# A transformer block with routed experts: the gated shared result and the residual move to ScalarE, x1 to the second sum, the offsets of the lists to TensorE

## The diff under test

- The gated shared result is made by ScalarE (two multiplications a pair of banks, with the gate as scale) and written over `xn2`, which is stored in `sum_a`; VectorE's multiply-add into x1 is gone. x1 itself is stored in `sum_b` instead of zeros.
- The residual `res` is made by ScalarE, a tile after each of four shared silus; GpSimd only makes its scale and bias. The next x is loaded when that is done.
- The offsets of the four token tiles are summed by TensorE in PSUM; the places of all four choices are found in one operation over 4x64 elements each instead of eight small ones. Routing is cut into parts between the front `hid` products. `counts` follows the fourth front product, not the third.
- The shared `hid` products stand between the scans, and two of them ahead of the first reciprocal.
- One Ln of a single column is issued before the squares of k.

```diff
@@ SyncE: stores
-                    sp.wait_ge(*pair_done.at(turn, "D1"))
+                    sp.wait_ge(*act_done.at(turn, "D1"))
                     sp.dma_start(sum_a[bass.ds((c - 1) * CHUNK, CHUNK), :].rearrange("(t p) d -> p t d", p=P),
-                                 x1[:, :, :]).then_inc(acc_out, 16)
+                                 xn2[:, :, :]).then_inc(acc_out, 16)
...
                 if turn.front:
+                    sp.wait_ge(*norm2.at(turn, "stats"))
                     sp.dma_start(sum_b[bass.ds(c * CHUNK, CHUNK), :].rearrange("(t p) d -> p t d", p=P),
-                                 padrow[:, 0:D].unsqueeze(1).to_broadcast([P, TT, D])).then_inc(zero_out, 16)
+                                 x1[:, :, :]).then_inc(x1_out, 16)
@@ TensorE: counts
-                    pe.matmul(scr[:, 1, 128:192], earlier[:, :], selb[:, :], start=True, stop=True)
-                    pe.matmul(scr[:, 1, 192:256], ones_b[:, :], selb[:, :], start=True, stop=True
-                              ).then_inc(*scr_full.did(turn, "count"))
+                    pe.matmul(scr[:, 1, 128:128 + (TT + 1) * E], earlier[:, :], selb[:, :], start=True, stop=False)
+                    for t in range(1, TT + 1):
+                        mm = pe.matmul(scr[:, 1, 128 + t * E:128 + (TT + 1) * E], ones_b[:, :], selb[:, 0:(TT + 1 - t) * E],
+                                       start=False, stop=t == TT)
+                    mm.then_inc(*scr_full.did(turn, "count"))
...
-                    front_up(0, 1, 2)
+                    front_up(0, 1, 2, 3)
                     if turn.shared:
                         counts()
-                    front_up(3, 4, 5, 6, 7)
+                    front_up(4, 5, 6, 7)
@@ ScalarE
+                def residual(*tiles):
...
+                    for t in tiles:
+                        i = nc.scalar.activation(res[:, t, :], xin[:, t, :], ACT.Identity, bias=sc1[:, 8, t:t + 1],
+                                                 scale=sc1[:, 7, t:t + 1])
...
                 def among_shared(n):
+                    if 1 <= n <= TT:
+                        residual(n - 1)
...
+                def gated(d):
+
+                    act.wait_ge(*pair_full.at(turn, f"D{d}"))
...
+                    for h in range(2):
+                        t = 2 * d + h
+                        i = nc.scalar.mul(xn2[:, t, :], ring[:, slot_of(turn, f"D{d}"), h, 0:D], sig[:, t:t + 1])
+                    i.then_inc(*act_done.did(turn, f"D{d}"))
...
                 if turn.shared:
                     hidden(turn, SHARED_UP, among_shared if turn.front else between)
+                if turn.shared:
+                    gated(0)
                 if turn.front:
                     for k in range(KD):
                         act.wait_ge(*mid.at(turn, f"y{k}"))
                         nc.scalar.copy(y_hi[:, k, :], kvsum[:, k, :]).then_inc(*rms_done.did(turn, f"yhi{k}"))
+                if turn.shared:
+                    gated(1)
+                if turn.front:
                     hidden(turn, FRONT_UP, between)
                 if turn.next:
                     turned(turn, "b")
                 if turn.next:
+
+                    nc.scalar.activation(log_one[:, :], eps_c[:, 0:1], ACT.Ln)
@@ VectorE
+            ROUTING = [(route_select,), (route_rank,), (), (), (route_slots,), (route_odds,), (route_shares,)]
...
-                    scans(wsum, ksb, wend, "wsum")
+                    scans(wsum, ksb, wend, "wsum", 0)
                     dve.wait_ge(*mid.at(turn, "wv"))
-                    shared_products(0)
-                    scans(kvsum, vsb, kvend, "kvsum")
-                    shared_products(1, 2)
+                    shared_products(1)
+                    scans(kvsum, vsb, kvend, "kvsum", 2)
+                    shared_products(3)
...
-                    shared_products(3)
+                    shared_products(4, 5)
+                    if turn.shared:
+                        shared_share()
                     dve.wait_ge(*mid.at(turn, "d"))
                     V.reciprocal(ksb[:, 0, :], qsb[:, 0, :]).then_inc(*mid.did(turn, "rec0"))
-                    shared_products(4, 5)
...
-                    for d in range(2):
-                        dve.wait_ge(*pair_full.at(turn, f"D{d}"))
-                        for h in range(2):
-                            t = 2 * d + h
-                            i = V.scalar_tensor_tensor(x1[:, t, :], ring[:, slot_of(turn, f"D{d}"), h, 0:D], sig[:, t:t + 1],
-                                                       x1[:, t, :], ALU.mult, ALU.add)
-                        i.then_inc(*pair_done.did(turn, f"D{d}"))
                 if turn.front and turn.next:
                     first_norm(turn, 0)
+                if turn.front and turn.shared:
+                    route_top(turn)
                 if turn.front:
                     for f in range(FT):
                         product(turn, f"S{f}")
-                        if turn.shared and f == 0:
-                            route_a(turn)
-                        if turn.shared and f == 3:
-                            route_b(turn)
+                        if turn.shared and f < len(ROUTING):
+                            for part in ROUTING[f]:
+                                part(turn)
@@ GpSimd
-                for t in range(TT):
-                    i = G.tensor_scalar(res[:, t, :], xin[:, t, :], sc1[:, 7, t:t + 1], sc1[:, 2, t:t + 1],
-                                        ALU.mult, ALU.subtract)
-                i.then_inc(*resid.did(turn, "res"))
+                G.tensor_scalar(sc1[:, 8, :], sc1[:, 2, :], -1.0, 0.0, ALU.mult, ALU.add).then_inc(*resid.did(turn, "less"))
```

More of the change, by code:

```diff
@@ L76 @@
 STEADY = CHUNKS - 2
-ROUTE = 11
+ROUTE = 9
 class Turn:
@@ L164, in build @@
         eps_c = sb("eps_c", [P, 1], F32)
+        log_one = sb("log_one", [P, 1], F32)
         filled = sb("filled", [P, E], F32)
@@ L204, in build @@
         mv1 = sb("mv1", [P, TT, 2], F32, dense)
-        sc1 = sb("sc1", [P, 8, TT], F32, dense)
+        sc1 = sb("sc1", [P, 9, TT], F32, dense)
         st2 = sb("st2", [P, TT, 6], F32, dense)
@@ L212, in build @@
         rsm = sb("rsm", [P, 4, TT], F32, dense)
-        selb = sb("selb", [P, TT * E], BF16, dense)
-        slot_f = sb("slot_f", [P, TT, TOPK], F32, dense)
+        selb = sb("selb", [P, (TT + 1) * E], BF16, dense)
+        slot_f = sb("slot_f", [P, TOPK, TT], F32, dense)
+        nth = sb("nth", [P, TOPK], F32, dense)
         slot_u = sb("slot_u", [P, TT * TOPK], U32, dense)
@@ L266, in build @@
         scr_full = Signal(sem("scr_full"), (), ["logit_t", "count"])
-        pair_done = Signal(sem("pair_done"), [*FRONT_UP, "W0", "W1"], ["x", *SHARED_UP, "D0", "D1"], ["b"],
-                           order=[e for e in FILLS if e not in ("stat", "k", "q", "v")])
+        pair_done = Signal(sem("pair_done"), [*FRONT_UP, "W0", "W1"], ["x", *SHARED_UP], ["b"],
+                           order=[e for e in FILLS if e not in ("stat", "D0", "D1", "k", "q", "v")])
         norm1 = Signal(sem("norm1"), (), (), ["stats", "aggr", "ve", "u0", "u1", "ue", "scale", "b"])
@@ L275, in build @@
         routed = Signal(sem("routed"), (), ["lg", "top", "less", "gt", "eq", "cgt", "need", "ceq", "ok", "tie", "sel", "selb",
-                                            "rank", "rsel", "off0", "off1", "off2", "off3", "off4", "slot",
-                                            *[f"{a}{k}" for k in range(TOPK) for a in ("m", "s")], "slotu",
+                                            "rank", "rsel", "slot", "filled", "place", "at", "slots", "slotu",
                                             "num", "den", "rec", "odds", "all", "inv", "share", "id", "token"])
@@ L280, in build @@
         x_top = Signal(sem("x_top"), (), ["hi0", "lo0", "hi1"])
-        act_done = Signal(sem("act_done"), ["stat"], (), ["k", "q", "v"])
+        act_done = Signal(sem("act_done"), ["stat"], ["D0", "D1"], ["k", "q", "v"])
         squares = Signal(sem("squares"), (), (), ["k", "q"])
@@ L292, in build @@
         pows = Signal(sem("pows"), ["n2"], (), ["n1a", "n1b"], order=["n1a", "n1b", "n2"])
-        resid = Signal(sem("resid"), (), (), ["rp", "nm", "res"])
+        resid = Signal(sem("resid"), (), (), ["rp", "nm", "less"])
+        res_done = Signal(sem("res_done"), ["res"])
         x_in = sem("x_in")
@@ L297, in build @@
         zero_out = sem("zero_out")
+        x1_out = sem("x1_out")
         pad_out = sem("pad_out")
@@ L430, in turn_ @@
                 if turn.front and turn.next:
-                    sp.wait_ge(*resid.before(turn, "res"))
+                    sp.wait_ge(*res_done.at(turn, "res"))
                     sp.dma_start(xin[:, :, :], x[bass.ds((c + 1) * CHUNK, CHUNK), :].rearrange("(t p) d -> p t d", p=P)
@@ L791, in between @@
                         upper_expert(n)
-                    if turn.front and turn.shared and n == 2:
+                    if turn.front and turn.shared and n == 1:
```

(85 more changed lines are left out.)

## The program it belongs to

```python
x = x + attn(layernorm(x))
x = x + ffn(layernorm(x))

def attn(x):                       # 256 -> 768, 256 -> 2048, 1024 -> 256
    q, k, v = split(rms(x) @ w_qkv.T)
    q = rms(q); k = rms(k); w = exp(k)
    y = sigmoid(q) * (cumsum(w * v) / (cumsum(w) + 1e-6))
    u, g = split(y @ w_swiglu.T)
    return x + u * silu(g) @ w_out.T

def ffn(x):                        # 16 experts of 176, the best 4 of a token; shared of 704
    probs = softmax(x @ gate_w.T)
    topk_w, topk_idx = top_k(probs, 4); topk_w /= topk_w.sum()
    shared = (silu_mul(x @ shared_gate_up.T) @ shared_down.T) * sigmoid(x @ gate_vec.T)
    return x + shared + sum_over_chosen_experts(expert(x) * topk_w)
```

## The kernel as it stood

| what | before |
|---|---|
| time, median of 3 | 1100.91 us (1095.85 to 1101.63) |
| time of the profiled execution | 1092.88 us |
| its span | 1091.1 us |
| granted TensorE clock, mean | 0.933 of full speed |
| PE busy | 899.3 us (82%) |
| DVE busy | 738.9 us (68%) |
| ACT busy | 485.2 us (44%) |
| POOL busy | 609.0 us (56%) |

### One profiled run, no edit

One profiled execution on the slowest core, in us unless ns is written; L12 is line 12 of the kernel. 1 busy time (PEld: TensorE's weight loads), 2 busy tenths in 40 slices (PEclk: granted clock), 3 DMA queues, 4 the chain that ended last, 5 costly groups with the idle time before them and its releaser, 6 DMA issues.

```text
span 1091.1 us, 20747 instructions
## 1 busy us (share of the span) xinstructions
PE 899.3 (82%) x5352; PEld 795.7 (73%) x5353; DVE 738.9 (68%) x1893; ACT 485.2 (44%) x1007; POOL 609.0 (56%) x479
## 2 busy tenths in 40 slices
PE   3189989889889889889889896619999999999930
PEld 2068768768778778768778775519998989989920
DVE  4764874974975965965965854966776767767623
ACT  3454524525435435335335332345655655655510
POOL 4044337637548548538538455635776777767740
PEclk9689999999999999989989998859999999999965
DMA  7930012012012102102102105485777877778769
GB/s 291 332 128 18 3 39 85 22 38 87 19 38 87 35 22 87 47 10 87 48 10 87 36 20 208 166 294 110 130 137 124 133 126 131 133 126 132 116 138 365
DMA packets 78481, 115.79 MB, mean 106 GB/s; under 512 B 8784, under 2 KB 66256, under 8 KB 78064
## 3 DMA queue, kind: packets, MB, share of 16 engines
q1 hardware_dynamic: 50368, 73.28, 20.8%
q0 software_dynamic: 26928, 37.90, 19.4%
q10 hardware_dynamic: 1152, 4.19, 0.9%
HBM read 59.51 MB, written 65.27 MB: 114 GB/s over the span
## 4 chain that ended last, share of the span: by engine, by line
PE 32%; issue 29%; POOL 23%; DVE 7%; DMA 5%; ACT 2%; SPq 1%; DVEq 0%; POOLq 0%; ACTq 0%
PE ring L503 19%; POOL listed L1414 9%; POOL hid_lo L1359 9%; PE scr L503 5%; POOL res L1407 3%; PE ring L660 3%; DMA part<-sum_b 2%; PE ring L677 1%; PE scr L692 1%; PE scr L693 1%; DMA sum_a<-ysb,put_now 1%; PE ring L678 1%; SPq L492 1%; DMA wraw<-w 1%; DVE hid L991 1%
## 5 line engine op out<-in xcount | busy, mean ns | idle before, releaser
L1359 POOL TENSOR_TENSOR hid_lo<-hid,hid_hi 128x512 fp32r<-128x512 f32 x112 | 161.0, 1446 | 199.5 <-ACT hid_hi L762 199.1
L1426 POOL DMA_INDIRECT sum_a<-ysb,put_now x72 | 111.8, 1553 | 79.9 <-ACT ysb L888 56.4
L1414 POOL DMA_INDIRECT listed<-xrow,slot_u x128 | 132.8, 1037 | 37.2 <-issue 37.0
L503 PE MATMUL ring<-feat_hi,whi 128*128 128x512 f32 x288 | 119.1, 414 | 35.9 <-DVE hid L991 28.7
L503 PE MATMUL ring<-y_hi,whi 128*128 128x512 f32 x256 | 106.9, 418 | 50.5 <-DVE hid L991 25.8
L503 PE MATMUL ring<-whi,hid_hi 128*128 128x256 f32 x448 | 127.5, 285 | 1.9 <-POOL hid_lo L1359 1.9
L1426 POOL DMA_INDIRECT sum_b<-ysb,put_now x72 | 111.8, 1553 | 27.4 <-DMA sum_b<-ysb,put_now 13.8
L503 PE MATMUL ring<-wlo,hid_hi 128*128 128x256 f32 x448 | 126.7, 283 | 0.0
L503 PE MATMUL ring<-whi,hid_lo 128*128 128x256 f32 x448 | 126.7, 283 | 0.0
L769 ACT ACTIVATE gate<-ring 128x512 f32<-128x512 f32 x112 | 66.1, 597 | 119.4 <-PE ring L503 119.4
L762 ACT CAST hid_hi<-hid 128x512 fp32r<-128x512 f32 x112 | 69.0, 618 | 110.5 <-DVE hid L991 110.3
(11 more groups left out here) (204 smaller groups left out, 2336.7 us busy)
## 6 DMA issues: line engine op xcount, KB each, us to landing
xg<-listed SPq DMA_DIRECT2D x144, 144.0 KB
eraw<-w_rows SPq DMA_DIRECT2D x16, 608.0 KB, 9.2
w_rows<-w_up SPq DMA_DIRECT2D x1, 5632.0 KB, 22.6
xin<-x SPq DMA_DIRECT2D x8, 512.0 KB, 3.5
sum_b<-padrow SPq DMA_DIRECT2D x8, 512.0 KB, 3.8
sum_a<-x SPq DMA_DIRECT2D x8, 512.0 KB, 3.0
part<-sum_a SPq DMA_DIRECT2D x8, 512.0 KB, 12.5
part<-sum_b SPq DMA_DIRECT2D x8, 512.0 KB, 13.9
```

The lines of the kernel that those rows point to most:

```text
L503: mm = pe.matmul(out, lhs[a], rhs[b], start=first and n == 0, stop=last and n == 2)
L1359: G.tensor_tensor(hid_lo[:, f, :], hid[:, silu.events[turn.kind].index(event) % 2, :], hid_hi[:, f, :].bitcast(F32), ALU.subtract).then_in ...
L1414: G.indirect_dma_start(out=listed, out_offset=bass.IndirectOffsetOnAxis(ap=slot_u[:, i:i + 1], axis=0), in_=xrow[:, i // TOPK, :], in_offs ...
L1426: G.indirect_dma_start(out=sums[j % SUMS], out_offset=bass.IndirectOffsetOnAxis(ap=put_now[:, at:at + 1], axis=0), in_=ysb[:, j, :], in_of ...
```

## On the chip

Run time went down by 1.5%.

The changed kernel takes 1081.95 us (median of 4, 1081.48 to 1083.64) where the kernel before, run beside it, takes 1098.42 us: a ratio of 0.985, 95% interval 0.982 to 0.989. It is faster by 1.5%, about 16 us; 36 us were forecast. The profiled executions lie 11.4 us apart (spans 1091.1 and 1079.7 us). The rest of the 16 us goes with TensorE's clock: over 13 further runs of the kernel before, the mean granted clock goes from 0.937 of full speed (in 1088.88 us) down to 0.917 (in 1100.82 us), while the four runs of the changed kernel had 0.934 to 0.939; at 0.937 on both sides the times are 1088.88 and 1081.87 us, 7 us apart. The prediction's range of 1052 to 1086 us holds the time, but the gain is 16 us and not 36.

The account below looks back on a forecast made before the run. TensorE was taken to bound the round, idling mostly behind VectorE's `hid`. Front idle 3.5 us plus net 1.7 us made 5.2 us a round, 36 us in seven rounds: 1100.9 to 1065 us, between 1052 and 1086.

Parts of the forecast that it names:

- The front products: TensorE's idle before front products, from routing in two lumps between `hid` products: all 3.5 us a round expected back.
- The pieces: Routing on VectorE, cut into parts of under 3 us, one per front `hid` product.
- The early Ln load: ScalarE's Ln table load, at most 1.28 us out of VectorE's chain to `y_lo`; 0.9 counted, part being hidden before.
- Net 1.7 us: VectorE's chain normalise, scans, reciprocals, `y_lo`, whose end the first front product needs: 1.7 us regained a round.
- 1.30 us wait for GpSimd: Wait in VectorE's chain to `y_lo`: expected to go, with some of it lost to the moved shared products.
- 5.2 us a round: Total expected gain in one round of the 512-token stage; 36 us in seven rounds.
- The cost of the new order: Last two shared products ahead of VectorE's first reciprocal: cost back some of the 1.30 us wait.
- The way to a slower kernel that the prediction named: Late down products or table loads hold `y_lo` up by 5 us a round: 1111 us; slower had 0.07.

## Looking back

### Why the prediction was right in direction and wrong in size

The measured outcome is 1081.95 against 1098.42 us, 1.5% faster, where 36 us were forecast. The main cause: splitting and shortening the routing takes away TensorE's 3.5 us wait for a late front product (`hid`) in six of seven rounds, but the same change stretches the chain on VectorE that makes the attention output (normalise, scans, reciprocals, `y_lo`) from 26.06 to 28.56 us a round. Operations of that chain now meet GpSimd's subtractions for the lower halves of the shared tiles, and TensorE, whose first front product needs the end of the chain, waits 3.84 us for `y_lo` where it did not wait. In the round read, 80.96 us became 78.71.

**The front products: right.** All 3.5 us of idle were forecast back, and none is left in the round. With the routing put back into two lumps the kernel took 1092.64 us, 10.7 us more than as changed. The term did not see that most of the wait goes without the split: with the new, fewer operations in two lumps it was 1.3 us. The pieces were to be under 3 us; the longest took 3.8 us (391.42 to 395.18), beside GpSimd's subtractions, and TensorE did not wait for it.

**The early Ln load: right.** Loading ScalarE's Ln table early was to bring the chain forward by 0.9 us; VectorE's idle before its first product of the chain fell from 2.46 to 1.58 us.

**The step that failed: "Net 1.7 us" for the chain to `y_lo`.** The prediction had the chain end 1.7 us earlier in a round: 0.9 us from the Ln load, and 0.8 from a 1.30 us wait for GpSimd that goes, less what the new order of the shared products costs. The sum took VectorE's operations at the length that they had before and only moved them. Counted from TensorE's transposes of x (345.27 us before, 340.08 after), the first front product came 32.5 us behind them in the kernel before (377.80) and 34.1 us behind them in the changed one (374.17): 1.6 us later instead of 1.7 earlier, a miss of 3.3 us. The rest of the round became 3.8 us shorter, where 3.5 was forecast, and so 5.2 us a round became 2.2 in the round read (1.9 on average over six rounds). Within the chain the 0.8 us did not come and 2.5 us were added. The 1.30 us wait went, but two waits for ScalarE's silu, 0.60 and 0.89 us, stand in its place. Three operations of VectorE got longer, where they now run into GpSimd's subtraction of the shared tiles: a copy of 128x4 from 0.18 to 1.09 us, two scans from 1.39 to 2.79, and the gate's scalar operation from 0.16 to 1.29, which before had stood behind the chain and now stands in it. Before, one pair of scans had met a subtraction, for 0.9 us. That GpSimd is the cause was shown by two kernels. With those subtractions cut to 16 of 512 columns, the work left out, the three were 0.17, 1.39 and 0.19 us, the chain 25.50 us and the kernel 1058.25 us. With only the scalar operation moved behind the first reciprocal, nothing left out, it took 0.10 us, the chain 27.37 and the kernel 1069.47 us.

The Trainium skill describes this on its page "SBUF — State Buffer", under "Who interferes with whom": VectorE and GpSimd share a pair of ports as an exclusive lock, which a copy or a scalar operation in a two-port mode takes and an operation with two inputs in SBUF contends for, and whichever comes second is blocked until the other's instruction ends. The trace agrees for the copy and the products: the copy ended at 354.08 us and GpSimd's subtraction at 354.05, and the `hid` products, with one input in PSUM, and the reciprocals kept their 0.69 and 3.34 us. One overlap in the kernel before, told in the last section, it does not explain.

**The cost of the new order: too small.** The prediction said that the last two shared products, now ahead of the first reciprocal, would cost some of the 1.30 us wait back. The new waits for silu, 1.49 us together, cost all of it. With all shared products where they stood before, and the gate's scalar operation behind them, the kernel took 1066.99 us, 15 us less than as changed; but with the scalar operation alone moved it took 1069.47. So most of the loss is the place where the new order put that operation, beside GpSimd, and the order of the products by itself is worth about 2.5 us. With the order kept and GpSimd's work cut, the chain was as short as 25.50 us.

**What the sum had no term for: the clock.** Behind the 3.84 us wait TensorE was granted its lower level, 1.2 GHz, for about 3.4 us, which costs 1.7 us, in all seven rounds. Before, the waits for front products were followed by the same in most rounds, and the total was 13.7 us in both traces, so between these two executions it moved and was not won. Most other runs of the kernel before were granted less clock than the profiled one, and about 5 of the 16 us between the medians go with that, which no term forecast either. Where the scalar operation alone was moved, the lower clock cost 5.1 us; with the shared products where they stood before, and no wait over 2 us in a round, nothing.

**The way to a slower kernel that the prediction named: not taken.** It was that table loads around ScalarE's residual tiles, or late down products gated ahead of `y_hi`, hold `y_lo` up. There were no table loads around the residual tiles. The gating held the chain up only where VectorE was early enough, by 1.77 us with the old order of the products; as changed, the gating ended at 369.93 us and the last product that `y_hi` needs at 372.66.

### What to carry to other kernels

Before moving small VectorE operations within a chain, lay GpSimd's timeline beside it: a copy or scalar operation of 0.2 us can take as long as the GpSimd instruction that it meets, and the price of a new order is what it meets there. A wait of TensorE is to be priced with the stretch at the lower clock that follows it in the trace, so the same idle time in several short waits can cost less than in one long one (38.3 us of waits in the kernel with the old order, none of it followed by the lower clock in its rounds, against 36.0 as changed). And taking one wait off the busiest engine is worth only as much as the next chain leaves: compare the chain's end with the moment at which the engine will come free after the change, not before.

### What the runs showed of the hardware that was not expected

- A VectorE operation on 4 elements a partition took 1.29 us where it met GpSimd's subtraction, and 0.10 to 0.19 us elsewhere. It goes both ways: GpSimd's subtraction took 1.43 to 1.67 us where it began during a scan, 1.30 where VectorE did not hold it up, and one of 16 columns 0.58 instead of 0.22 us.
- Not every overlap held VectorE up. Before, GpSimd's four residual tiles (128x256, from 351.10 to 358.87) ran beside four scans that took 2.77 us (2.67 in the kernel with the old order, where GpSimd was idle then) and a copy of 128x4 that kept 0.18. There it was GpSimd that got longer: 1.94 us a tile, where its first four tiles, from 17.70 us, took 1.21 each. Why GpSimd gave way there and VectorE elsewhere is open.
- The lower clock came with waits of 3.8 us in seven of seven rounds, with waits of 3.5 us (the kernel before) in five of six, of 2.6 us in two of seven, of 2.3 us in four of seven, and in the kernel with the old order, where no wait in the rounds was over 1.7 us, in none. It lasted about 3.4 us, or twice that. Two rounds of one kernel with waits of 2.63 and 2.64 us took 75.93 and 77.55 us.
